# Own queries earlier, late expert products in halves, the first query mask on ScalarE: a reordered last part of a gated cross-attention kernel

### What does this kernel compute?

```python
x = x + tanh(g_xattn[0]) * L0_xattn(layernorm(x), ctx)          # 16 heads of 16, then a relu MLP
x = x + tanh(g_ffn[0]) * L0_ffn(layernorm(x))
x = x + tanh(g_xattn[1]) * L1_xattn(layernorm(x), ctx)          # 8 heads of 64
x = x + tanh(g_ffn[1]) * L1_ffn(layernorm(x))

def L0_ffn(h):                                 # product-key experts, 8 heads, keys in two halves
    q = h @ Wq + bq
    q = (q - q.mean((0, 1, 2))) / sqrt(q.var((0, 1, 2)) + eps) * gamma + beta
    s0, s1 = l2norm(q[..., :32]) @ l2norm(key0).T, l2norm(q[..., 32:]) @ l2norm(key1).T
    # the 4 best of s0 and the 4 best of s1, their 16 pairs, softmax over the pairs -> w, idx
    eh = gelu(einsum('bshkd,bsd->bshk', down[idx], h))
    return einsum('bshko,bshk->bso', up[idx], eh * w)

def L1_xattn(h, ctx):
    q, k, v = h @ Wq, ctx @ Wk, ctx @ Wv       # 8 heads of 64, 100 queries, 361 keys
    return merge(softmax(q @ k.T / 8) @ v) @ Wo + bo

def L1_ffn(h):                                 # no nonlinearity: the sum over e of w1[e] @ w2[e] is one matrix
    return sum(h @ w1[e] @ w2[e] for e in range(8))
```

### Which lines change?

- TensorE: the queries of own sequence 1 for the first feed-forward (`own_queries`) are made in two halves, before the last sequence's queries and between own products 3 and 4, into bank 0 rather than bank 3. Two own products change their bank from 0 to 2. Own product 1 stands before the transposes of the last x, where it stood behind the queries; a `fill(3)` there is gone.
- TensorE: the three late expert products are cut into halves. The first stands before `key_scores(1)`, the second is split around the gates and the feed-forward of sequence 0, the third is split around the transpose of x and the queries of the second attention. A `fill(6)` behind these queries becomes a `fill(2)` ahead of them; a `fill(9)` near the end becomes `fill(6)`.
- ScalarE masks the queries of sequence 0, in two activations; VectorE did it. The mask of sequence 1 stays on VectorE, and its queries and first scores move into the end of the attention of sequence 0. The sums of exponentials get a buffer for each sequence.
- VectorE: eight of sequence 1's sixteen `mark` steps move ahead of the first feed-forward's residual, and the normalised x of sequence 0 comes before `keep(1)`. The late expert product is added, and the first row maxima are taken, before the halving sums of sequence 1 instead of after them. `cross` is cut in two parts.
- The last layer norm subtracts only the mean before the transpose (`centre`). GpSimd multiplies the reciprocal root by the gate, and that factor is applied in the last addition (`add_last`).

```diff
@@ -185,7 +185,7 @@
         STEPS = range(1, B)

         OWN = [(i, kind, n) for i in range(NB) for kind, count in (("K", 4), ("V", 3)) for n in range(count)]
-        OWN_BANK = [3, 4, 0, 3, 4, 0, 1, 2, 0, 1, 2, 0, 1, 2]
+        OWN_BANK = [3, 4, 2, 3, 4, 2, 1, 2, 0, 1, 2, 0, 1, 2]

         def kT1(i, c):

@@ -611,7 +611,13 @@
                     pool.wait_ge(xl3_ready, m + 1)
                     nc.gpsimd.tensor_tensor(xs[:, m, :], xs[:, m, :], gbo[:], ALU.add).then_inc(biased3, 1)
                 for m in range(NB):
-                    root(m, 1, ln4_var, ln4_eps, ln4_rstd)
+                    pool.wait_ge(ln4_var, m + 1)
+                    nc.gpsimd.tensor_tensor(vare[:, 1, :], mv[:, 1, 1:2], eps[:], ALU.add).then_inc(ln4_eps, 1)
+                    pool.wait_ge(ln4_eps, 2 * m + 1)
+                    need(pool, f_free[0], (f3("out") + 1) * m)
+                    nc.gpsimd.tensor_tensor(rstd[:, 1, :], vare[:, 1, :], half[0:S, :], ALU.pow).then_inc(ln4_eps, 1)
+                    pool.wait_ge(ln4_eps, 2 * m + 2)
+                    nc.gpsimd.tensor_tensor(rstd[:, 1, :], rstd[:, 1, :], tgate[0:S, 3:4], ALU.mult).then_inc(ln4_rstd, 1)

             @block.scalar
             def _(act):
@@ -822,11 +828,12 @@
                 nc.scalar.activation(hidden[:], hidden[:], ACT.Gelu).then_inc(gelu_done, 1)
                 act.wait_ge(gelu_done, 1)
                 nc.scalar.activation(warm, eps[:], ACT.Exp).then_inc(gelu_done, 1)
+                drain_own(1)
                 act.wait_ge(tail_full, tail("x2T", B - 1) + 1)
                 nc.scalar.activation(xTe[:, :, 0:S], bank(7, 2, S), ACT.Copy, scale=0.5).then_inc(tail_free, 1)
                 act.wait_ge(tail_free, tail("qf", B - 1) + 1)
                 nc.scalar.activation(qsq15, bank(7, 4, S + 1)[:, :, 0:S], ACT.Square).then_inc(squared, 1)
-                drain_own(1, 2, 3)
+                drain_own(2, 3)
                 for i in range(2):
                     act.wait_ge(stack_loaded[i], STACKS * (B // 2))
                 act.wait_ge(qaffine, 1)
@@ -836,31 +843,37 @@
                 drain_scores(0)
                 drain_own(6)
                 split_hi(act, B + 1, ctx_loaded, ctx_hi)
-                act.wait_ge(own_q_full, 1)
+                act.wait_ge(own_q_full, 2)
                 for c in range(4):
-                    last = nc.scalar.activation(qn[:, 1, c, :], bank(3, 4, S)[:, c, :], ACT.Identity, scale=qscale, bias=qbias[:, c:c + 1])
+                    last = nc.scalar.activation(qn[:, 1, c, :], bank(0, 4, S)[:, c, :], ACT.Identity, scale=qscale, bias=qbias[:, c:c + 1])
                 last.then_inc(qn_ready[1], 1)
                 act.wait_ge(qn_ready[1], 1)
                 nc.scalar.activation(qsq[:, 1], qn[:, 1], ACT.Square).then_inc(qsq_ready, 1)
                 weigh_exponentials(0)
                 drain_scores(1)
-                drain_own(7, 8, 9, 10, 11, 12, 13)
+                drain_own(7, 8, 9, 10, 11)
                 weigh_exponentials(1)
+                drain_own(12)
                 drain(0, "gT", gT[:], bank(6, 2, S))
+                drain_own(13)
                 drain(0, "x3T", xT[:], bank(6, 2, S))
+                act.wait_ge(a_full[0], 1)
+                for i in range(2):
+                    last = nc.scalar.activation(qz1[:, :, i, :], bank(0, 4, S), ACT.Copy, scale=headmask1[:, i:i + 1])
+                last.then_inc(a_free[0], 1)
                 for b in range(NB):
                     exponential(b, 0)
                     exponential(b, 1)
-                    if b >= 1:
-                        drain(b - 1, "oT", oT[:], bank(5 + b, 4, S))
                     for h in range(H1):
+                        drain_transposed(b, h)
+                        if b >= 1 and h == 0:
+                            drain(b - 1, "oT", oT[:], bank(5 + b, 4, S))
                         if h + 2 < H1:
                             exponential(b, h + 2)
-                        drain_transposed(b, h)
                         if b + 1 < NB:
-                            if h == 1:
+                            if h == 2:
                                 drain(b + 1, "gT", gT[:], bank(7 + b, 2, S))
-                            if h == 6:
+                            if h == 5:
                                 drain(b + 1, "x3T", xT[:], bank(7 + b, 2, S))
                         if b >= 1 and h == 6:
                             drain(b - 1, "x4T", xT2[:], bank(5 + b, 2, S))
@@ -1160,11 +1173,12 @@
                     dve.wait_ge(topped, 17 * m + 16)
                     nc.vector.memset(top8[:, m, :, TOP:8], FILL).then_inc(topped, 1)

-                def mark(m):
+                def mark(m, groups):

                     dve.wait_ge(topped, 17 * m + 17)
-                    carry(14 + m)
-                    for g in range(16):
+                    if groups[0] == 0:
+                        carry(14 + m)
+                    for g in groups:
                         nc.vector.match_replace(marked[:, m, g, :], top8[:, m, g, :], score[:, m, g, :], TAKEN).then_inc(marked_ready, 1)

                 def keep(m):
@@ -1173,41 +1187,45 @@
...
-                def cross(m):
-
-                    dve.wait_ge(picked, 10 * m + 4)
-                    nc.vector.tensor_tensor(outer.rearrange("p h (i j) -> p h i j", i=8),
-                                            prb[:, :, 0, 0:8].unsqueeze(3).broadcast_to([S, 8, 8, NKEY]),
-                                            prb[:, :, 1, :].unsqueeze(2).broadcast_to([S, 8, 8, NKEY]), ALU.mult).then_inc(picked, 1)
-                    nc.vector.reduce_sum(beyond[:], prb[:, :, 0, 8:NKEY], AX.XY).then_inc(picked, 1)
+                def cross(m, *parts):
+
+                    for p in parts:
+                        if p == 0:
+                            dve.wait_ge(picked, 11 * m + 4)
+                        rows = slice(4 * p, 4 * p + 4)
+                        nc.vector.tensor_tensor(outer[:, rows, :].rearrange("p h (i j) -> p h i j", i=8),
+                                                prb[:, rows, 0, 0:8].unsqueeze(3).broadcast_to([S, 4, 8, NKEY]),
+                                                prb[:, rows, 1, :].unsqueeze(2).broadcast_to([S, 4, 8, NKEY]), ALU.mult).then_inc(picked, 1)
+                    if parts[-1] == 1:
+                        nc.vector.reduce_sum(beyond[:], prb[:, :, 0, 8:NKEY], AX.XY).then_inc(picked, 1)

...
@@ -1221,6 +1239,18 @@
                     residual(m, "y2", 2)
                     dve.wait_ge(f_free[m], f3("y2") + 1)
                     norm3(m, 0, ln3_stat, ln3_var)
+
+                def centre(m):
+
+                    dve.wait_ge(ln4_var, m + 1)
+                    nc.vector.tensor_scalar(xl[:, 1, :], xs[:, m, :], mv[:, 1, 0:1], None, ALU.subtract).then_inc(xl4_ready, 1)
+
+                def add_last(m):
+
+                    dve.wait_ge(f_full[m], f3("out") + 1)
+                    dve.wait_ge(ln4_rstd, m + 1)
+                    nc.vector.scalar_tensor_tensor(xs[:, m, :], bank(6 + m, D, parts=S), rstd[:, 1, :], xs[:, m, :], ALU.mult,
+                                                   ALU.add).then_inc(f_free[m], 1)

                 def after_xattn(m):

@@ -1254,46 +1284,49 @@
                 squares(0)
                 square_norms(0)
                 largest(0)
-                mark(0)
+                mark(0, range(16))
                 split_mix(dve, B + 1, ctx_hi, ctx_mix)
                 keep(0)
                 square_norms(1)
                 softmax(0)
-                cross(0)
+                cross(0, 0, 1)
                 halve(0, 4, 2, 1)
                 weigh(0)
                 largest(1)
+                mark(1, range(8))
                 after_ffn(0)
-                mark(1)
+                mark(1, range(8, 16))
+                norm_apply(0, 0, ln3_rstd, xl3_ready)
                 keep(1)
-                norm_apply(0, 0, ln3_rstd, xl3_ready)
                 softmax(1)
-                cross(1)
-                halve(1, 4)
-                mask_heads(0)
+                cross(1, 0, 1)
                 dve.wait_ge(late_full, len(LATE))
                 for mo in range(2):
                     nc.vector.tensor_tensor(prod[:, mo, :], bank(3 + mo, D), prod[:, mo, :], ALU.add).then_inc(late_added, 1)
+                row_maxima(0, 0, 1)
+                halve(1, 4)
+                row_maxima(0, 2)
                 halve(1, 2, 1)
-                row_maxima(0, 0)
+                row_maxima(0, 3)
                 weigh(1)
-                row_maxima(0, 1, 2, 3, 4)
+                row_maxima(0, 4, 5)
                 after_ffn(1)
-                row_maxima(0, 5)
+                row_maxima(0, 6)
                 norm_apply(1, 0, ln3_rstd, xl3_ready)
-                row_maxima(0, 6, 7)
+                row_maxima(0, 7)
+                mask_heads(1)
+                row_maxima(1, 0)
                 weigh_values(0)
-                mask_heads(1)
-                row_maxima(1, 0, 1, 2, 3, 4)
```

(130 more changed lines are left out.)

### Where does the old version spend its time?

The page is one execution under the profiler, slowest core; times in us unless marked ns, Lnnn a source line. Parts: engine busy times, 40 slices in busy tenths (PEclk is TensorE's granted clock), DMA queues, the critical chain, the costliest instruction groups (busy, mean ns, idle before and its releaser), DMA issues.

```text
span 456.7 us, 10703 instructions; the slowest of 8 cores (446.9 to 456.7 us)
## 1 busy us (share of the span) xinstructions
PE 422.5 (93%) x4189; PEld 363.8 (80%) x4189; DVE 314.7 (69%) x664; ACT 215.3 (47%) x471; POOL 122.3 (27%) x204
## 2 busy tenths in 40 slices
PE   7798999999999999999999999999979898988896
PEld 7686888888888788988888788887758688776685
DVE  4589577787878778787878788787612469675332
ACT  4434454736365474645546474563514535205440
POOL 6345043332223235222413343130102117001000
PEclk9999999999999999999999999999989998989999
DMA  7347683956758575484857744575732300200000
GB/s 172 91 111 202 155 231 81 242 157 152 202 129 228 172 176 124 115 228 122 224 148 180 197 124 105 163 195 143 184 121 70 139 1 1 92 0 2 0 1 19
DMA packets 48378, 59.35 MB, mean 130 GB/s; under 512 B 8952, under 2 KB 42952, under 8 KB 48328
## 3 DMA queue, kind: packets, MB, share of 16 engines
q1 hardware_dynamic: 47496, 58.03, 47.7%
q10 hardware_dynamic: 832, 0.63, 0.6%
HBM read 30.81 MB, written 0.20 MB: 68 GB/s over the span
## 4 chain that ended last, share of the span: by engine, by line
PE 60%; SPq 12%; DVE 12%; ACT 9%; issue 3%; DMA 3%; POOL 0%; POOLq 0%; DVEq 0%; ACTq 0%
PE psum L1427 10%; PE psum L1306 7%; PE psum L1393 6%; PE psum L1375 6%; PE psum L1538 6%; PE psum L1556 5%; SPq L365 5%; SPq L373 5%; ACT prob L671 5%; DVE mx L910 4%; PE psum L1354 3%; PE psum L1798 2%; PE psum L1622 2%; PE psum L1687 2%; DMA e<-in_L_xattn_Wv 2%
## 5 line engine op out<-in xcount | busy, mean ns | idle before, releaser
L910 DVE TENSOR_REDUCE mx<-psum 100x4 f32<-100x1444 f32 (+1 forms) x72 | 106.6, 1489 | 18.5 <-PE psum L1354 18.5
L671 ACT ACTIVATE prob<-psum 120x800 f32<-120x800 f32 (+1 forms) x96 | 75.3, 844 | 29.8 <-PE psum L1375 29.8
L1375 PE MATMUL psum<-qstack,kstack 128*122 128x200 f32 x384 | 56.5, 284 | 4.5 <-DMA qstack<-qhi 3.3
L1375 PEld LDWEIGHTS psum<-qstack,kstack 128*122 128x122 f32 x384 | 48.4, 186 | 8.8 <-ACT prob L671 3.6
L1427 PE MATMUL psum<-e 128*128 128x256 f32 x208 | 52.1, 395 | 0.0
L1427 PEld LDWEIGHTS psum<-e 128*128 128x128 f32 x208 | 38.4, 194 | 6.5 <-issue 2.1
L1306 PE MATMUL psum<-wctx,cparts 128*122 128x256 f32 x240 | 40.5, 299 | 1.2 <-DVE cparts L226 1.1
L1393 PE MATMUL psum<-prob,v 120*32 120x100 f32 (+1 forms) x1536 | 36.5, 250 | 0.0
L523 POOL TENSOR_TENSOR qm<-qT,pairmask 128x400 f32<-128x400 f32 x16 | 13.9, 872 | 80.4 <-DVE qT L899 80.4
L1306 PE MATMUL psum<-cparts,wctx 128*128 128x362 f32 x160 | 33.8, 341 | 1.6 <-DVE klo L891 1.6
L1393 PEld LDWEIGHTS psum<-prob,v 120*32 120x32 f32 (+1 forms) x1536 | 32.9, 109 | 2.3 <-issue 0.5
(11 more groups left out here) (256 smaller groups left out, 757.6 us busy)
## 6 DMA issues: line engine op xcount, KB each, us to landing
kstack<-khi SPq DMA_DIRECT2D x128, 90.5 KB, 3.4
e<-in_w1T SPq DMA_DIRECT2D x16, 512.0 KB, 4.1
e<-in_w SPq DMA_DIRECT2D x16, 512.0 KB, 5.2
qstack<-qhi SPq DMA_DIRECT2D x128, 50.0 KB, 2.3
kstack<-klo SPq DMA_DIRECT2D x64, 90.5 KB, 3.1
ctx<-in_ctxT SPq DMA_DIRECT2D x15, 361.0 KB, 4.3
qstack<-qlo SPq DMA_DIRECT2D x64, 50.0 KB, 2.4
xs<-in_x SPq DMA_DIRECT2D x6, 200.0 KB
```

Source lines behind the costliest of these rows:

```text
L671: nc.scalar.activation(prob[0:MSIZE[mc], mc, 8 * h:8 * h + 8, :].rearrange("p (g j) s -> p g (j s)", g=2), psum[0:MSIZE[mc], 2 * h:2 * h + ...
L910: nc.vector.reduce_max(mx[:, 8 * c + 2 * q + a:8 * c + 2 * (q + heads):2], psum[0:S, q:q + heads, 0:M], AX.X).then_inc(quad_free, 1)
L1375: last = nc.tensor.matmul(bank(2 * h + q // 2, 4 * S, parts=MWIDE)[:, 2 * S * (q % 2):2 * S * (q % 2) + 2 * S], kstack[:, b % 2, h, q, chu ...
```

### How fast was the old version?

| what | us |
|---|---|
| time, median of 2 runs | 457.04 (456.42 to 457.65) |
| the profiled execution: its own time | 458.4 |
| its span, core 2 (the slowest; all cores 446.9 to 456.7) | 456.7 |
| TensorE busy over the span | 422.5 (93%) |
| VectorE busy over the span | 314.7 (69%) |
| ScalarE busy over the span | 215.3 (47%) |
| 365 to 382 us: TensorE busy of 17.0 | 14.4 |
| 382 to 390.6 us: TensorE busy of 8.6; granted clock | 8.6; 0.80 |
| 395.8 to 401.5 us: TensorE busy of 5.7; granted clock | 3.5; 1.00 |
| 401.5 to 407 us: TensorE busy of 5.5; granted clock | 5.5; 0.69 |
| 411 to 426 us (attention of sequence 0): TensorE busy of 15.0 | 13.3 |
| 433 to 445 us (most of the attention of sequence 1): TensorE busy of 12.0 | 11.7 |

### What happened to the run time?

The kernel now needs 3.3% less time.

| what | before | after |
|---|---|---|
| time, median (range) | 457.07 us (455.11 to 459.99, 10 runs) | 441.58 us (439.3 to 445.19, 11 runs) |
| ratio after / before | | 0.9669, 95% interval 0.9632 to 0.9706 |
| span of the profiled execution, slowest core | 456.7 us (core 2) | 441.3 us (core 5) |
| spans of all cores | 446.9 to 456.7 us | 435.4 to 441.3 us |
| TensorE busy / VectorE busy / ScalarE busy | 422.5 / 314.7 / 215.3 us | 415.8 / 313.2 / 216.5 us |

The kernel is faster by 15.5 us. Busy time fell by 6.7 us on TensorE and hardly at all on the others. Most of the gain is therefore time in which TensorE stood still.

What follows compares the result with a forecast made beforehand. The prediction took TensorE's nearly full list as the limit from about 360 us. Savings summed to 10.0 us; one halving sum of 1.22 us against them left 8.8, about 9, giving 448.0 us, range 444 to 452.5.

Steps and rivals of the forecast that it cites:

- Everything up to the first attention scores, order alone: Last part before the first attention: own product 1.0 us, `qn` wait 1.6, x wait 2.2, six dummies 1.5 come off.
- an own product: TensorE, wait for the last normalised x: own product 1 slips into it, taking about 1.0 us off the path.
- the wait for the normalised queries `qn`: Key scores of the second sequence: its queries are there early, so TensorE's 1.6 us wait for ScalarE goes.
- the wait for x of sequence 0: Transposes of x: normalising before `keep(1)`, with half of `mark(1)` done earlier, ends their 2.2 us wait.
- six dummy matmuls: Behind the queries: six dummies, 1.5 us, give way to half a late product while ScalarE masks.
- The clock: Late product behind the wait for x: full 2.4 GHz expected without the wait, 3.62 us instead of 5.33, 1.7 us gained.
- The halving sums between row maxima: VectorE, first attention: halving sums now stand between the first row maxima, a loss of one such sum, 1.22 us.
- strongest way to a slower kernel: First attention: VectorE, delayed by halving sums among row maxima, starves TensorE, whose clock drops; time 459 us.
- The mask and queries of sequence 1: Start of sequence 1's attention: the second mask no longer stands before its first scores, 1.1 us gained.
- The last transposes without the root: End of the kernel: the last transpose no longer waits for the reciprocal root, 0.9 of 2.0 us gained.

### Why was the prediction wrong in size and right in direction?

The main cause of the outcome is that TensorE no longer stands still in the last part, and that its clock no longer drops behind the places where it stood. On a core whose clock never dropped the last part went from 96.0 to 84.6 us. Waits of TensorE's matmuls fell there from 10.6 to 3.1 us, and twelve dummy matmuls of 0.24 us each are gone, together 10.4 of the 11.5 us. Three of the eight cores, the slowest among them, had lost another 3.2 us to the slower clock in the kernel before (99.2 us) and lose none in the kernel after. With nothing but dummy matmuls put into the two long waits, the kernel before took 453.48 us instead of 456.55. The time is 441.58 us; the forecast was 448.0 with a range down to 444, so the gain of 15.5 us was taken for 9.

Point by point:

- **Everything up to the first attention scores, order alone: right in sum, in part by luck.** The forecast had 1.0 us for an own product (one of the products of keys and values) slipped into the wait for the last normalised x, 1.6 for the wait for the normalised queries `qn`, 2.2 for the wait for x of sequence 0 and 1.5 for six dummy matmuls, 6.3 us together. Measured on the undisturbed cores: 54.11 to 47.56, 6.55 us. TensorE's idle time fell by 4.6 us and its busy time by 2.0. In parts: the wait that the own product fills fell from 1.33 to 0.49 us, and the two waits of 1.6 and 2.2 went as forecast, but a new one of 0.7 us for the weighted gates came in. That loss was made good by what the forecast had not counted, a wait of 0.75 us for the batch statistics and three more dummies (nine fewer instead of six, 2.2 us instead of 1.5). With VectorE's old order around x put back in the kernel after, the 2.2 us wait returned to the hundredth.
- **The clock: mis-sized, 1.7 us forecast, 3.2 measured.** The step charged the drop behind the wait for x only. The drop behind the wait for `qn` was in the table of stretches before the change too, as a granted clock of 0.80 from 382 to 390.6 us, and it is 1.5 us: four key products took 5.10 us on a core that dropped and 3.58 on one that did not. That dummy matmuls alone in the two waits made the kernel before faster (453.48 against 456.55, ratio 0.9922 with an interval of 0.9895 to 0.9949) shows that idle time of TensorE is what lets the clock fall. With a wait put back into the kernel after, the 2.2 us for x or 2.8 us for the first exponential, the drop came back, on seven and on eight of the eight cores.
- **ScalarE's order: left out, 0 forecast, 2.8 us measured.** The new list drains head h's transposes before it takes the exponential of head h+2. The old order, put back alone, costs 2.83 us over both attentions. The profile before had the sign of it, five waits of TensorE for `pT`, the copy of the transposed probabilities, with 1.6 us in all and 0.4 at most. In the old order an exponential stood between the transposes and the copy that TensorE's next product needs. With its accumulator read it takes 0.65 us on ScalarE (400.15 to 400.80 us), and in that run it had first waited 0.82 us for its row maximum. The Trainium skill, in "TensorE: Matmul & The Clock Gate", section "Architectural detail: the array is 16× 32×32, not 1× 128×128", says that ScalarE and VectorE are strict FIFO, that is, each takes its instructions in their order. The trace agrees: with the old order put back, transposes done at 399.46 us had their product started only at 401.16, with a wait of 0.80 us for the copy.
- **The halving sums between row maxima: wrong in sign.** The forecast took off 1.2 us for them and made them its strongest way to a slower kernel (459 us). VectorE had the room for them: in the kernel after it still waits 0.65 and 1.16 us for TensorE inside the first attention, and between the first transposes and the next sequence's scores TensorE has no wait for a row maximum's exponential in the list. Put back ahead of the first row maximum the halving sums cost 3.9 us on most cores: 2.3 us of wait, about 1.6 us of slower clock behind it (a granted clock of 0.59 for 4.2 us). So a starved TensorE whose clock then drops, which the forecast feared of the new order, comes with the other one. What the sums cost between the row maxima is 0.2 us at most, by an estimate from the same run (the attention of sequence 0 grew by 1.6 us without them, the slower clock accounts for 1.7), and not 1.2. VectorE was the tighter engine up to the first row maximum only, and there the change took work off it.
- **The mask and queries of sequence 1, 1.1 us: right.** With these queries and first scores put back behind the first attention, the last part takes 1.1 us more. ScalarE's mask of sequence 0 had no term of its own: in the kernel before the dummy matmuls ran until 400.1 us (on core 5) and the mask was done at 399.9. With those gone it is worth 1.5 us, which is part of the 6.55 above.
- **The last transposes without the root, 0.9 us: right by the timelines.** From the last attention output to them it took 5.80 us before and 4.87 after. This piece was not put back alone.

The three misses, 1.5 + 2.8 + 1.2, are 5.5 of the 6.4 us between forecast and time. Costs measured by putting pieces back one at a time need not add up exactly, so this is an account to within some tenths. The start of the last part, 0.7 us earlier on the slowest core of after, is no work of the change.

### What carries over to other kernels?

Behind a long wait of TensorE, look at the granted clock of the next stretch and at every core: here waits of 1.6 and 2.2 us cost some cores 1.5 and 1.7 us more by the slower clock, and dummy matmuls in them got that part back at once. When two engines hand small pieces to and fro, ask of each list whether the next item is one that the bottleneck waits for, or one that it will want two pieces later; several waits of 0.3 us that recur for each head are a sign that the order is wrong. Side work belongs behind the first item that starts a pipeline, where its engine will be waiting anyway, and not ahead of it.

### What did the runs show of the hardware that was not expected?

- In one profile of each kernel, waits of TensorE as short as 1.6 us were followed by a drop of the granted clock on three of eight cores, waits of 2.2 us on five of eight (seven of eight in the kernel with that wait put back), and a wait of 2.8 us on all eight. A wait of 1.4 us was followed by none. The loss each time was 1.3 to 1.7 us, on two cores 3 us. The Trainium skill, in "TensorE: Matmul & The Clock Gate", section "What's actually happening", describes a gate that sets the clock by how busy the array has lately been and whose monitor runs on freely, not in step with the kernel. By that, cores with the same instructions may come out differently, and the traces agree: 96.0, 97.7 and 99.2 us for one and the same list. What sets the phase on a core was not tried.
- Apart from the clock, the cores repeat the last part within 0.05 us. Differences of 1 us that the time of the whole kernel (439.3 to 445.19 us over 11 runs) hides are plain in one profile.
